# DLRM tower on one core: twice as many turned steps, their row sums shared by two engines, reduction in groups of two

**Profile.** The page is one execution under the profiler, slowest core; times in us unless marked ns, Lnnn a source line. Parts: engine busy times, 40 slices in busy tenths (PEclk is TensorE's granted clock), DMA queues, the critical chain, the costliest instruction groups (busy, mean ns, idle before and its releaser), DMA issues.

```text
span 907.3 us, 23206 instructions
## 1 busy us (share of the span) xinstructions
PE 839.1 (92%) x7424; PEld 538.2 (59%) x7424; DVE 607.3 (67%) x644; ACT 568.2 (63%) x4265; POOL 713.1 (79%) x1542
## 2 busy tenths in 40 slices
PE   0378997799999999999999999999999999999998
PEld 0244654456666666666566666666566666666666
DVE  0137876457787677867787587766777667776771
ACT  0016875067783778557784687647783678657784
POOL 6888888888888888888888888888888888880000
PEclk9979998899999999999999999999999999999999
DMA  9411111111111111111111101111111111110000
GB/s 347 153 22 22 24 22 23 22 21 23 22 25 22 23 22 23 23 23 22 23 24 22 23 21 23 23 23 23 21 25 21 22 22 23 23 23 2 2 1 1
DMA packets 19977, 28.92 MB, mean 32 GB/s; under 512 B 8968, under 2 KB 9616, under 8 KB 18960
## 3 DMA queue, kind: packets, MB, share of 16 engines
q0 software_dynamic: 16384, 16.81, 9.5%
q1 hardware_dynamic: 3472, 10.63, 3.2%
HBM read 27.40 MB, written 0.01 MB: 30 GB/s over the span
## 4 chain that ended last, share of the span: by engine, by line
PE 79%; POOL 15%; issue 3%; DMA 2%; DVE 1%; POOLq 0%; ACT 0%; DVEq 0%
PE m_ps L505 33%; PE acc L535 17%; PE m_ps L521 12%; POOL gathered L246 10%; PE tr L458 7%; PE tr L444 3%; POOL x_half L221 3%; PE tr L464 3%; POOL x_fold L229 2%; DMA gathered<-in_tbl,idx 2%; PE m_ps L507 1%; PE m_ps L458 1%; PE tr L470 1%; PE m_ps L464 0%; DMA idx<-in_ids 0%
## 5 line engine op out<-in xcount | busy, mean ns | idle before, releaser
L246 POOL DMA_INDIRECT gathered<-in_tbl,idx x512 | 490.2, 958 | 91.0 <-POOL x_fold L229 78.3
L400 DVE TENSOR_TENSOR prod<-m_ps,x_t 128x1024 f32<-128x1024 f32 x384 | 455.3, 1217 | 152.9 <-PE m_ps L507 116.6
L331 ACT ACTIVATE turned<-turned 128x64 f32<-128x64 f32 x2048 | 489.8, 242 | 26.1 <-DVE turned L415 21.1
L505 PE MATMUL m_ps<-x_t,k_sb 64*128 64x256 f32 x1536 | 401.0, 395 | 7.2 <-issue 5.3
L507 PE MATMUL m_ps<-x_t,k_sb 64*128 64x256 f32 x1536 | 401.5, 396 | 0.0
L331 ACT ACTIVATION_READ_ACCUMULATOR turned<-turned 128x1 f32 x2048 | 386.7, 189 | 0.0
L505 PEld LDWEIGHTS m_ps<-x_t,k_sb 64*128 64x128 f32 x1536 | 277.1, 190 | 132.7 <-issue 85.9
L507 PEld LDWEIGHTS m_ps<-x_t,k_sb 64*128 64x128 f32 x1536 | 276.8, 190 | 0.0
L535 PE MATMUL acc<-prod,sel 128*32 128x256 f32 x3072 | 186.7, 384 | 0.0
L415 DVE TENSOR_TENSOR turned<-m_ps,gathered 128x1024 f32<-128x1024 f32 x128 | 155.7, 1216 | 43.6 <-PE m_ps L521 34.2
L221 POOL TENSOR_TENSOR x_half<-gathered 128x32 f32<-128x32 f32 x512 | 134.1, 262 | 13.9 <-DMA gathered<-in_tbl,idx 4.2
(11 more groups left out here) (31 smaller groups left out, 122.0 us busy)
## 6 DMA issues: line engine op xcount, KB each, us to landing
gathered<-in_tbl,idx POOLq DMA_INDIRECT x512
k_sb<-in_kmat SPq DMA_DIRECT2D x7, 1024.0 KB, 13.7
w_sb<-in_w SPq DMA_DIRECT2D x1, 1280.0 KB
k_sb<-in_kmat SPq DMA_DIRECT2D x2, 256.0 KB, 3.8
k_sb<-in_kmat SPq DMA_DIRECT2D x1, 512.0 KB, 5.9
w_sb<-in_w SPq DMA_DIRECT2D x1, 512.0 KB
idx<-in_ids SPq DMA_DIRECT2D x1, 256.0 KB, 2.6
z_sb<-in_dense_t SPq DMA_DIRECT2D x8, 16.0 KB
```

Of the source, the lines that this page charges most:

```text
L246: nc.gpsimd.indirect_dma_start(out=gathered[:, t, G % GR, f * D:(f + 1) * D], out_offset=None, in_=tables[2 * (STAGES - 1 - a) + f], in_of ...
L331: last = nc.scalar.activation(row, row, ACT.Copy, accum_out=z_turned[:, t, 16 * c + n:16 * c + n + 1])
L400: nc.vector.tensor_tensor(prod[:, r % PR, :, :].rearrange("p u (e n) -> p u e n", e=2), m_ps[:, p % MR, :, :].rearrange("p u (e n) -> p u ...
L505: nc.tensor.matmul(m_ps[:, p % MR, 0, n * QB:(n + 1) * QB], k_sb[0:D, at + n, :], x_t[0:D, slot(q, a0), :], start=True, stop=True)
```

**Old kernel.**

| | before |
|---|---|
| time, median of 3 runs | 905.91 us (905.75 to 906.49) |
| the profiled execution: its time | 909.06 us |
| its span | 907.3 us |
| PE busy | 839.1 us (92%) |
| DVE busy | 607.3 us (67%) |
| ACT busy | 568.2 us (63%) |
| POOL busy | 713.1 us (79%) |
| PE busy from 330 to 440 us | 109.84 of 110 us |
| PE granted clock from 200 us on | 1.00 |
| POOL instructions from 825 us on | 0 |

**Reference program.**

```python
e = jnp.stack([tbl_0[ids[:, 0]], ..., tbl_31[ids[:, 31]]], axis=1)   # 2048 x 32 x 64
z = jnp.sum(x, axis=-1)
outer = jnp.einsum('bpd,pde,bpe->bp', x[:, II, :], kernels, x[:, JJ, :])
z = jnp.concatenate([z, outer], axis=1)
h = jnp.concatenate([z, dense_ctx], axis=1)
h = jnp.maximum(h @ W_top1 + b_top1, 0.0)
h = jnp.maximum(h @ W_top2 + b_top2, 0.0)
y = h @ W_top3
```

**Change tried.** Of a pass's 64 steps 32 are turned instead of 16, and 32 even instead of 48. Three of each eight turned steps are summed by VectorE in one `tensor_reduce` of their whole 1024 columns, the others by ScalarE as before; each engine has its own buffers. From the second pass on one turned step follows each even step; in the first they lag by four, and the last five all come behind the last even step. Even steps are reduced in groups of two instead of four. The transposes of the row sums and of the turned sums become separate events, the turned sums take two blocks of 128 instead of one (of 5 blocks in all, as before), and the transposes of x wait for GpSimd's halving instead of the gathers' landing. The row sums of two stages are taken by one instruction. The K blocks after the third load are loaded one load for each five halvings.

```diff
-BR = 3
+BA = 4
+BD = 1
...
-TURNED = [(1, 0), (1, 1), (1, 2), (2, 0), (2, 1), (2, 2), (3, 10), (3, 11)]
+TURNED = [(1, _m) for _m in range(4)] + [(2, _m) for _m in range(4)] + [(3, _m) for _m in range(8)]
 NT = len(TURNED) * TILES
+BY_VECTOR = [_i % 8 in (0, 3, 5) for _i in range(NT)]
...
-GROUP = 4
+GROUP = 2
...
-TURNED_AFTER = [8 + 49 * _i // 20 for _i in range(NT)]
...
+TURNED_FIRST = [min(NE - 1, _i + 4) for _i in range(NT)]
+TURNED_LATER = list(range(NT))
...
+STEPS = [order_of(TURNED_FIRST)] + [order_of(TURNED_LATER)] * (NQ - 1)
...
-STAGE_AHEAD_OF = [38, 42, 46, NE + 2, NE + 6, NE + 10, NE + 18, NE + 26]
+STAGE_AHEAD_OF = [NE - 2, NE - 1, NE + 2, NE + 3, NE + 7, NE + 11, NE + 19, NE + 23]
...
-    for _g, _e in ((1, ("t", 0)), (2, ("h1", 0)), (3, ("h1", 1)), (4, ("h1", 2)), (5, ("h1", 3)),
-                   (7, ("h2", 0)), (8, ("h2", 1)), (10, ("y", 0))):
-        BEHIND[_q, GROUP * _g + GROUP - 1] = [(_e[0], _q - 1, _e[1])]
+    AHEAD[_q, 1] = [("xsum", _q - 1, 0)]
+    AHEAD[_q, 5] = [("t", _q - 1, 0)]
+    for _n, _e in enumerate((("h1", 0), ("h1", 1), ("h1", 2), ("h1", 3), ("h2", 0), ("h2", 1), ("y", 0))):
+        BEHIND[_q, 2 * GROUP * (_n + 1) + GROUP - 1] = [(_e[0], _q - 1, _e[1])]
...
             for n, size in enumerate(K_LOADS):
+                if n > 2:
+
+                    sp.wait_ge(x_halved, 5 * (n - 2))
...
+            def sum_turned(q, i):
+                c, t = divmod(i, TILES)
+                dve.wait_ge(prod_ready, q * NS + STEP_OF[q]["turned", i] + 1)
+                if q >= 2:
+
+                    dve.wait_ge(tr_filled, place("t", q - 2, 0))
+                nc.vector.tensor_reduce(z_turned[:, q % 2, t, 16 * c:16 * c + 16],
+                                        turned_dve[:, (q * NTD + RANK[i]) % BD, :, :].rearrange("p f (u n) -> p f u n", n=D),
+                                        axis=AX.X, op=ALU.add).then_inc(summed_dve, 1)
...
             def transpose(q, a):
                 G, n = q * STAGES + a, STAGES_AT_ONCE[q]
-                for landed in gather_landed:
-                    pe.wait_ge(landed, (G + n) * GATHERS // IN_FLIGHT * 16)
+                pe.wait_ge(x_halved, (G + n) * GATHERS)
```

More of the change, by code:

```diff
@@ L24, in pair_index @@
     return i * F - i * (i + 1) // 2 + j - i - 1
-TURNED = [(1, 0), (1, 1), (1, 2), (2, 0), (2, 1), (2, 2), (3, 10), (3, 11)]
+TURNED = [(1, _m) for _m in range(4)] + [(2, _m) for _m in range(4)] + [(3, _m) for _m in range(8)]
 NT = len(TURNED) * TILES
+BY_VECTOR = [_i % 8 in (0, 3, 5) for _i in range(NT)]
+RANK = [sum(v == BY_VECTOR[_i] for v in BY_VECTOR[:_i]) for _i in range(NT)]
+NTD = sum(BY_VECTOR)
+NTA = NT - NTD
 EVEN = []
@@ L56, with order_of @@
 FIRST = [min(s for s, e in enumerate(EVEN) if any(a in d for d in e)) for a in range(STAGES)]
-TURNED_AFTER = [8 + 49 * _i // 20 for _i in range(NT)]
[L60 to L64, removed]
+TURNED_FIRST = [min(NE - 1, _i + 4) for _i in range(NT)]
+TURNED_LATER = list(range(NT))
+def order_of(turned_after):
+    steps = []
+    for e in range(NE):
+        steps.append(("even", e))
+        steps += [("turned", i) for i, at in enumerate(turned_after) if at == e]
+    return steps
+STEPS = [order_of(TURNED_FIRST)] + [order_of(TURNED_LATER)] * (NQ - 1)
+STEP_OF = [{e: s for s, e in enumerate(steps)} for steps in STEPS]
 K_AT = {}
 _n = 0
-for _what, _i in STEPS:
+for _what, _i in STEPS[0]:
     if _what == "even":
@@ L76 @@
 NK = _n
-LAST_TURNED = {c: max(STEP_OF["turned", i] for i in range(NT) if TURNED[i // TILES][0] == c) for c, _ in TURNED}
+LAST_TURNED = [{c: max(at["turned", i] for i in range(NT) if TURNED[i // TILES][0] == c) for c, _ in TURNED} for at in STEP_OF]
 QUADS_OF_BLOCK = 16
@@ L86 @@
 NB = NG // GROUPS_OF_BLOCK
-ZTURNED, ZSHORT = NB, NB + 1
-NZ = NB + 2
+TURNED_OF_BLOCK = P // (4 * COLS)
+ZB = len(TURNED) // TURNED_OF_BLOCK
+ZTURNED, ZSHORT = NB, NB + ZB
+NZ = NB + ZB + 1
 SUM_ROWS = F
@@ L104 @@
 for _q in range(1, NQ):
-    for _g, _e in ((1, ("t", 0)), (2, ("h1", 0)), (3, ("h1", 1)), (4, ("h1", 2)), (5, ("h1", 3)),
-                   (7, ("h2", 0)), (8, ("h2", 1)), (10, ("y", 0))):
-        BEHIND[_q, GROUP * _g + GROUP - 1] = [(_e[0], _q - 1, _e[1])]
+    AHEAD[_q, 1] = [("xsum", _q - 1, 0)]
+    AHEAD[_q, 5] = [("t", _q - 1, 0)]
+    for _n, _e in enumerate((("h1", 0), ("h1", 1), ("h1", 2), ("h1", 3), ("h2", 0), ("h2", 1), ("y", 0))):
+        BEHIND[_q, 2 * GROUP * (_n + 1) + GROUP - 1] = [(_e[0], _q - 1, _e[1])]
     for _a in range(0, STAGES, 2):
         AHEAD.setdefault(divmod(NE * (_q - 1) + STAGE_AHEAD_OF[_a // 2], NE), []).append(("x", _q, _a))
-ORDER = [e for q in range(NQ) for s in range(NE) for e in AHEAD.get((q, s), []) + BEHIND.get((q, s), [])] + [("t", NQ - 1, 0)]
+ORDER = [e for q in range(NQ) for s in range(NE) for e in AHEAD.get((q, s), []) + BEHIND.get((q, s), [])]
+ORDER += [("xsum", NQ - 1, 0), ("t", NQ - 1, 0)]
 PLACE = {e: n for n, e in enumerate(ORDER)}
@@ L142, in dlrm_tower @@
         prod = sb("prod", [P, PR, 2, 2 * QB])
-        turned = sb("turned", [P, BR, 2, COLS * P])
-        z_turned = sb("z_turned", [P, TILES, P])
+        turned_act = sb("turned_act", [P, BA, 2, COLS * P])
+        turned_dve = sb("turned_dve", [P, BD, 2, COLS * P])
+        z_turned = sb("z_turned", [P, 2, TILES, ZB * P])
         z_sb = sb("z_sb", [P, 2, NZ, QB])
@@ L180, in dlrm_tower @@
         x_summed = sem("x_summed")
-        turned_summed = sem("turned_summed")
+        summed_act = sem("summed_act")
+        summed_dve = sem("summed_dve")
         z_kept = sem("z_kept")
@@ L242, in _ @@
                     pool.wait_ge(x_halved, (G - GR + 1) * GATHERS)
-                    if a // COLS in LAST_TURNED:
-                        pool.wait_ge(prod_ready, (q - 1) * NS + LAST_TURNED[a // COLS] + 1)
+                    if a // COLS in LAST_TURNED[q - 1]:
+                        pool.wait_ge(prod_ready, (q - 1) * NS + LAST_TURNED[q - 1][a // COLS] + 1)
                 nc.gpsimd.indirect_dma_start(
@@ L257, in _ @@
             sp.dma_start(idx[:], ids).then_inc(idx_loaded, 16)
[L258 to L261, removed]
             sp.dma_start(b1_sb[:], b1).then_inc(small_loaded, 16)
@@ L264, in _ @@
             sp.dma_start(w3_sb[:], w3).then_inc(small_loaded, 16)
+            at = 0
+            for n, size in enumerate(K_LOADS):
+                if n > 2:
+                    sp.wait_ge(x_halved, 5 * (n - 2))
+                sp.dma_start(k_sb[:, at:at + size, :], kmat[:, at * P:(at + size) * P].rearrange("p (d n) -> p d n", n=P)).then_inc(k_loaded[n], 16)
+                at += size
             sp.dma_start(w1_sb[:], w1.rearrange("(k p) n -> p k n", p=P)).then_inc(weights_loaded, 16)
@@ L302, in keep_y, with keep_sums_of_x, keep_turned @@
                 nc.scalar.activation(y_sb[:], tr[0:1, 0, :], ACT.Copy).then_inc(tr_kept, 1)
-            def keep_sums(q):
+            def keep_sums_of_x(q):
+                act.wait_ge(tr_filled, place("xsum", q, 0))
+                nc.scalar.activation(z_sb[0:SUM_ROWS, q % 2, ZSHORT, :], tr[0:SUM_ROWS, 0, :], ACT.Copy).then_inc(tr_kept, 1)
+            def keep_turned(q):
                 act.wait_ge(tr_filled, place("t", q, 0))
-                nc.scalar.activation(z_sb[:, q % 2, ZTURNED, :], tr[:, 0, :], ACT.Copy)
-                nc.scalar.activation(z_sb[0:SUM_ROWS, q % 2, ZSHORT, :], tr[0:SUM_ROWS, 1, :], ACT.Copy).then_inc(tr_kept, 1)
+                nc.scalar.activation(z_sb[:, q % 2, ZTURNED:ZTURNED + ZB, :], tr[:, 0:ZB, :], ACT.Copy).then_inc(tr_kept, 1)
             def keep(what, q, n):
@@ L311, in keep @@
                     keep_x(q, n)
+                elif what == "xsum":
+                    keep_sums_of_x(q)
                 elif what == "t":
-                    keep_sums(q)
+                    keep_turned(q)
                 elif what == "h1":
@@ L326, in sum_turned @@
                 c, t = divmod(i, TILES)
-                act.wait_ge(prod_ready, q * NS + STEP_OF["turned", i] + 1)
+                act.wait_ge(prod_ready, q * NS + STEP_OF[q]["turned", i] + 1)
                 for u in range(2 * COLS):
                     n = 2 * COLS * f + u
-                    row = turned[:, (q * NT + i) % BR, f, u * D:(u + 1) * D]
-                    last = nc.scalar.activation(row, row, ACT.Copy, accum_out=z_turned[:, t, 16 * c + n:16 * c + n + 1])
-                last.then_inc(turned_summed, 1)
+                    row = turned_act[:, (q * NTA + RANK[i]) % BA, f, u * D:(u + 1) * D]
+                    last = nc.scalar.activation(row, row, ACT.Copy,
+                                                accum_out=z_turned[:, q % 2, t, 16 * c + n:16 * c + n + 1])
+                last.then_inc(summed_act, 1)
             def sums_due(step):
@@ L336, in sums_due @@
                     q, at = divmod(step - SUM_BEHIND[f], NS)
-                    if 0 <= q < NQ and STEPS[at][0] == "turned":
-                        sum_turned(q, STEPS[at][1], f)
```

(90 more changed lines are left out.)

**Effect.** New time over old: 0.9847, so faster.

| | before | after |
|---|---|---|
| time, median of 4 runs | 906.2 us (905.75 to 906.79) | 892.38 us (891.61 to 892.97) |
| ratio, 95% interval | | 0.9847 (0.983 to 0.9864) |
| span of the profiled execution | 907.3 us | 891.2 us |
| GpSimd's last fold ends | 818.8 us | 818.6 us |

The kernel got 1.5% faster, and GpSimd ends at the same time in both. The profiled execution of before took 909.06 us, 2.9 over its median, that of after 892.97, 0.6 over: some 2 of the 16.1 us between the spans are not the change's.

What follows compares the result with a forecast made beforehand. The prediction took GpSimd to become the limit at 100.5 us a pass, in place of TensorE. Its sum was 906 - 8 (seven passes) - 10 (transposes) + 3 (end) = 891 us, 8 times in 10 between 872 and 914.

Steps and rivals of the forecast that it cites:

- TensorE bounds the passes before, GpSimd lies just below: After the first pass, before the change: TensorE without gaps at 102.7 us a pass, GpSimd never held up at 100.5 us.
- TensorE would need 98 us: TensorE per pass after the change: 7.8 us less for 16 reductions, some 3 us back for changes between matmul kinds.
- VectorE at 95 us, without room: VectorE per pass: products 77.9 us, 12 added reduces 14.6 us, with row sums about 95 us; no room to catch up.
- GpSimd becomes the limit; a pass takes 101.5 us: Passes after the first: GpSimd limits at 100.5 us, three engines close beneath, taken as 101.5 us; seven passes save about 8 us.
- VectorE's added work hardly slows GpSimd: GpSimd's passes: 64 gathers at 1.57 us, 100.5 us, kept as its figure after the change; no slowing priced in.
- Transposes of x sit earlier in the pass, which gains 10 us where gathers decide: Where gathers decide the time: transposes of x placed earlier in the pass gain some 10 us.
- The first pass gains nothing: First pass: still ends on its gathers, and its bunched turned steps cost about what they save.
- The end costs 3 us more: End of the kernel: the last turned sums, now at the very end, cost about 3 us.
- The rival, ScalarE's copies behind its sums, 6 us a pass: Copies out of `tr` queue behind 3.83 us sums; TensorE waits 6 us, pass 105 us, about 917 us; slower 0.20.

**Why the prediction was right, and where its sum was not.**

The forecast was 891 us, faster; 892.38 us was measured. The main cause of the gain stands: the change takes 16 of 48 reductions a pass from TensorE, which had paced the kernel. With as many reductions put back as repeats and all else of the change kept, the kernel took 906.04 us, the time of before. What else the change does adds up to nothing: in that run the first two passes were 11.5 us shorter than before, and the eighth pass with the end 9.0 us longer. The change gains no more because GpSimd becomes the next limit: with one GpSimd operation a gather left out from the third pass on (the fold, so that the row sums of those passes are not computed), the changed kernel took 867.55 us.

- **TensorE bounds the passes before, GpSimd lies just below.** Right from the third pass on; in the second TensorE still waited 11.2 us for gathers. Without the folds the kernel before took 906.08 us beside 905.88. Its pass was put at 102.7 us from one pair of MLP pieces. The mean of five passes is 103.34 in the profiled execution, which at 909.06 us was a long one, and 102.7 without the folds. Single passes of the trace differ by 2 us (102.15 to 104.36), so one pair is a poor measure, and this one was lucky.
- **TensorE would need 98 us.** Close: 97.73 us a pass with GpSimd out of the way, 96.9 of them busy, and by the run with the reductions put back about 96. The 3 us that the forecast added for more changes between kinds of matmul were too much: beside 102.7 - 7.8 us these figures leave 1 to 2.
- **VectorE at 95 us, without room.** The cost of a reduce was right (1209 ns beside a product's 1215), the sum too high: durations were added, but the next operation starts 1.13 us after the last, so that 76 products and sums are 86 us. With VectorE's sums cut to 2 columns of 64 the kernel gained only 3.4 us.
- **GpSimd becomes the limit; a pass takes 101.5 us.** The limit is right: 101.76 us measured, and the first turned product of each pass from the third on waits 2.85 to 4.66 us for rows that GpSimd has yet to halve. The size is right by luck. The forecast took 100.5 us of GpSimd and put 1 us on top because three engines stood close beneath it. They cost nothing: two of the five passes took 100.73 us, which is 64 steps of GpSimd at 1.573. The other three took 102.42 to 102.49 us: between the rows awaited at the head of each of them and those awaited at the head of the pass before it lies a stop of GpSimd, two gathers 3.36 to 3.42 us apart. GpSimd's own mean, stops included, was 101.75 us for 64 gathers (from the 113th to the 443rd).
- **VectorE's added work hardly slows GpSimd.** Its halving went from 262 to 264 ns, its fold from 225 to 226, and 64 gathers from 101.45 to 101.75 us; with the reductions put back, and VectorE as busy, they took 101.47. The Trainium skill ("SBUF — State Buffer", section "SBUF: two separate sides") says that GpSimd and VectorE block each other only where VectorE runs in a 2-port mode or reads two operands from SBUF; the trace agrees as far as it goes, since these products read one operand from PSUM and the reduces read one in all.
- **Transposes of x sit earlier in the pass, which gains 10 us where gathers decide.** This step failed: the first two passes got 16.5 us shorter, 11.2 of it in the second, for another reason than the one given. Counted in steps, the transposes sit later: those of stages 8 and 9 stand behind 14 steps of a pass instead of 6, those of 10 and 11 behind 22 instead of 11. While gathers set the time, TensorE then has work to do ahead of each wait; in the second pass of the kernel before it waited 11.2 us for gathers at three transposes, until 182.8 us for stages 10 and 11. The second pass fell from 120.3 to 109.1 us. With the old share of turned steps in a similar order (12 and 19 steps ahead of the same transposes) it took 113.8, with the reductions put back into the changed kernel 113.9: so 6.5 us come from the order and 4.8 from the reductions, which is all of the 11.2.
- **The first pass gains nothing.** Wrong too: it ended 5.4 us earlier. With the old share of turned steps and the old order of this pass's steps it still ended 4.0 us earlier, and with the reductions put back 5.2: so the order of its steps is not the main cause, and the reductions are not. The spread load of K (the first pass's last gather starts at 103.23 us instead of 104.77) and the later transposes for the second pass changed there as well and were not tried alone: which of them it was stays open.
- **The end costs 3 us more.** Mis-sized: the eighth pass and the end cost 8.3 us more. From the start of the last product to the end it is 25.2 us instead of 19.6: TensorE's last layers wait for ScalarE to sum the last turned steps, 7.75 us in one piece; before, such sums ran beside TensorE's last reductions. The wait costs a second time: TensorE had stood since 869.3 us, and its granted clock was 0.50 (1.2 of 2.4 GHz) from 871.7 to 878.5 us, where before it stayed at 1.00. The first nine TensorE instructions of the last layers behind it took 4.0 us, where nine took 1.9 before. The pass itself is 2.8 us longer, with the wait of 4.61 us for GpSimd at its head.
- **The rival, ScalarE's copies behind its sums, 6 us a pass.** Such waits exist but are covered here: TensorE waited 1.1 us a pass for a copy in three passes of the changed kernel, which took no longer than GpSimd's 101.75 us. With the old number of turned steps bunched at the head of the pass they came into the open: TensorE waited 2.6 us a pass for copies, 1.9 of it for copies that queue behind sums, with passes of 106.20 us, 917.73 us in all.

That the sum came out near is luck in part, since two errors met: the first two passes gave more than forecast, the end took more (8 + 10 - 3 = 15 us forecast, 16.5 + 7.9 - 8.3 = 16.1 us of the spans measured, 13.8 us between the medians).

The way to see the limit is the wait. The Trainium skill ("Perfetto Trace Analysis", section "Identifying the Most-Contended Engine") calls the busy share of VectorE, ScalarE or GpSimd a fair measure of how close one is to the roofline. Here it does not tell which engine is the limit: VectorE and GpSimd are both 80% busy over the span, and 87 and 88% in the passes 3 to 7, but taking some 94 us of work from VectorE gave 3.4 us, and taking the folds of six passes from GpSimd gave 25 us.

**What to carry to other kernels.**

When work is taken from the engine that sets the pace, price the next engine by its step, start to start and with its stops, and not by its busy share: the gain ends there (here 5.6 us a pass offered, from 103.3 to 97.7, and 1.6 taken). Count the order around a wait in steps of work that stand ahead of it, not by its index in a loop. And work moved to a slower path wants a look at the last pass, where nothing is left to cover it.

**What had not been expected of the hardware.**

GpSimd's pace of 1.57 us a gather was the same before and after; leaving out a fold listed at 0.226 us brought it to 1.40 us, 0.17 us less. VectorE's fp32 operations of 1024 columns are listed at 1.21 to 1.22 us but follow each other every 1.13 us.

After the 112th gather and each 110 further ones, in both kernels, two gathers start 3.36 to 3.42 us apart instead of 1.57. It goes by gathers and not by GpSimd's instructions: with the folds left out it came at the same gathers, there 1.93 us apart instead of 1.40. Why GpSimd stops there stays open.

TensorE's granted clock fell to 0.50 for 3.4 us behind its waits at the heads of the third, the fourth and the eighth pass of the changed kernel. The third and fourth were no longer for it (102.42 and 102.46 us, where the sixth, at 1.00 throughout, took 102.49): GpSimd's pace covered the loss. At the very end nothing covered it.
